# x spread two steps ahead, x products moved ahead of the rows, and a tanh with a three-slot scan

**Profile.** One profiled execution on the slowest core, in us unless ns is written; L12 is line 12 of the kernel. 1 busy time (PEld: TensorE's weight loads), 2 busy tenths in 40 slices (PEclk: granted clock), 3 DMA queues, 4 the chain that ended last, 5 costly groups with the idle time before them and its releaser, 6 DMA issues. The chain is left out here.

```text
span 516.5 us, 4578 instructions; the slowest of 8 cores (509.2 to 516.5 us)
## 1 busy us (share of the span) xinstructions
PE 317.0 (61%) x1417; PEld 229.8 (44%) x1417; DVE 453.1 (88%) x630; ACT 388.7 (75%) x771; POOL 106.5 (21%) x90
## 2 busy tenths in 40 slices
PE   0283782855562556874974956850982963489943
PEld 0273771745552543562652643640561641256513
DVE  0989898999995999999899899996896996897996
ACT  0089779887576899968888997983799899883860
POOL 0513114142114132132122131103114111000000
PEclk9997786996875786975986995975895896676966
DMA  8200000000000000000000000000000000000000
GB/s 230 82 1 1 0 1 0 0 1 1 0 2 0 0 1 1 1 0 0 1 1 0 1 0 1 2 0 0 0 1 1 1 1 0 20 1 0 1 0 20
DMA packets 2040, 4.85 MB, mean 9 GB/s; under 512 B 480, under 2 KB 1120, under 8 KB 1888
## 3 DMA queue, kind: packets, MB, share of 16 engines
q1 hardware_dynamic: 2016, 4.56, 3.1%
HBM read 4.30 MB, written 0.26 MB: 9 GB/s over the span
## 5 line engine op out<-in xcount | busy, mean ns | idle before, releaser
L540 ACT ACTIVATE x_links<-x_links 128x383 f32<-128x383 f32 x176 | 89.0, 521 | 12.4 <-POOL x_links L345 12.4
L384 PE MATMUL x_prod<-ones,bias_in 128*128 128x512 f32 x44 | 34.3, 780 | 96.4 <-POOL diag L261 69.2
L345 POOL TENSOR_SCALAR x_links<-x_links 128x1016 f32<-128x1016 f32 x22 | 35.0, 1590 | 202.4 <-DVE x_links L732 112.1
L742 DVE TENSOR_REDUCE h_sums<-h_links 128x8 f32<-128x3064 f32 x22 | 72.4, 3332 | 0.1
L440 PE MATMUL side<-hs_all,wT 128*128 128x512 f32 x96 | 54.1, 678 | 24.0 <-ACT gate L573 14.9
L384 PEld LDWEIGHTS x_prod<-ones,bias_in 128*128 128x128 f32 x44 | 10.9, 249 | 107.3 <-POOL diag L261 73.5
L508 ACT ACTIVATE x_grid_part<-x_prod 128x512 f32<-128x512 f32 x44 | 28.4, 650 | 30.7 <-PE x_prod L388 30.6
L732 DVE TENSOR_TENSOR_SCAN h_links<-keep,h_grid_part 128x1024 f32<-128x1024 f32 x22 | 49.3, 2275 | 1.9 <-ACT h_grid_part L508 1.9
L732 DVE TENSOR_TENSOR_SCAN x_links<-keep,x_grid_part 128x1024 f32<-128x1024 f32 x22 | 50.3, 2285 | 0.0
L508 ACT ACTIVATE h_grid_part<-h_prod 128x512 f32<-128x512 f32 x44 | 26.3, 599 | 23.9 <-PE h_prod L388 21.5
L515 ACT COPY x_links<-x_prod 128x512 f32<-128x512 f32 x44 | 38.0, 871 | 7.9 <-PE x_prod L395 7.1
(11 more groups left out here) (192 smaller groups left out, 979.0 us busy)
## 6 DMA issues: line engine op xcount, KB each, us to landing
hs_all<-in_xT_all SPq DMA_DIRECT2D x1, 2048.0 KB, 11.4
gate<-in_w_ffn SPq DMA_DIRECT2D x1, 576.0 KB, 12.6
gate<-in_x_rep SPq DMA_DIRECT2D x1, 352.0 KB, 3.5
gate<-in_wx_rep SPq DMA_DIRECT2D x1, 256.0 KB, 3.6
gate<-in_wh_rep SPq DMA_DIRECT2D x1, 256.0 KB, 4.8
xT_own<-in_xT_own SPq DMA_DIRECT2D x1, 256.0 KB, 12.8
x_own<-in_x_own SPq DMA_DIRECT2D x1, 256.0 KB, 2.6
out<-x_own SPq DMA_DIRECT2D x2, 128.0 KB, 1.8
```

The costliest lines, as they stand in the source:

```text
L345: nc.gpsimd.tensor_scalar(minus_slots(c)[:, rows, 0:P - 1], prefix_slots(c)[:, rows, 0:P - 1], -1.0, 1.0, ALU.mult, ALU.mult).then_inc(neg ...
L384: nc.tensor.matmul(out, bias_in[:, :], ones[:, :], start=True, stop=False)
L540: nc.scalar.activation(row, row, ACT.Copy, accum_out=sums[X][:, n:n + 1]).then_inc(x_rows_summed, 1)
L742: return v.tensor_reduce(sums[H][:, rows], links[H][:, rows, 0:CHAIN - 1], AX.X, ALU.add)
```

**Starting point.**

| | before |
|---|---|
| time, median of 3 (lowest to highest) | 518.04 us (516.09 to 518.55) |
| the profiled execution | 518.33 us, span of its slowest core 516.5 us |
| VectorE busy | 453.1 us, 88% of the span |
| ScalarE busy | 388.7 us, 75% |
| TensorE busy | 317.0 us, 61% |
| GpSimd busy | 106.5 us, 21% |
| rows of x on ScalarE (L540, 176) | 89.0 us and 35.3 us of reading the sums |
| scan of x prefixes, of h prefixes (L732, 22 each) | 50.3 us, 49.3 us |
| sums of h (L742, 22) | 72.4 us |
| scan of the tanh (L794, 11) | 34.0 us |
| TensorE idle ahead of the first bias matmul of a bank (L384) | 96.4 us, 69.2 of it until a diagonal from GpSimd |

**Task.**

```python
xw = einsum('ntd,dh->nth', x, Wx) + b                 # x: (128, 32, 128)
h_t = tanh(xw_t + h_{t-1} @ Wh)                       # 32 steps, h_0 = cond_1024
x_ffn = act_qdq(hs)                                   # 16-bit grid, scale from the largest |value| of all
up, gate = act_qdq(x_ffn @ dequant(w_up).T), act_qdq(x_ffn @ dequant(w_gate).T)   # 4-bit weights
sig = fixed_qdq_u16(sigmoid(gate))
gate = act_qdq(gate * sig)
o = act_qdq(gate * up)
return x + o @ dequant(w_down).T
```

**Modification.**

1. `diag` of x becomes two buffers that take turns; GpSimd spreads x for step t + 2 during step t, right behind both negations of x, and waits for products of x that are a step old.
2. GpSimd no longer computes anything for the tanh. Its cross-partition reductions (`share`) come behind the second negation.
3. In the tanh the eight correction terms are no longer entries of the long scan. Seven terms are written to `terms`, summed by two reductions into one entry, and the scan has three entries per coefficient: 16 x 11 x 3 = 528 elements instead of 1408. The two halves of the square are made on 16 elements, and four products are made by two instructions of 352 elements.
4. TensorE and ScalarE take the first two grid products of x for step t + 1 ahead of the rows of x of step t; the rest of x follows in the order low, grid, low, and side work stands ahead of each of them.
5. ScalarE sums four of the 16 rows of x between its grid copies of h.
6. The bias matmuls of three of the four banks of h are issued ahead of the wait for the diagonal of h.
7. The side tiles start one slot later (7 slots instead of 8). The early sigmoids of the last step stand behind all its gate tiles.
8. VectorE sums h ahead of scaling the states or the products.

```diff
-TERMS = 8
+SLOTS = 3
+TERMS = 7
-        TILE_SLOTS = range(GRID_SLOT + 1, SLOTS_PER_STEP - 1)
+        TILE_SLOTS = range(GRID_SLOT + 2, SLOTS_PER_STEP - 1)
...
-        diag = [sb(f"diag{c}", [P, G, OWN, K], F32R) for c in (X, H)]
+        diag = [[sb(f"x_diag{i}", [P, G, OWN, K], F32R) for i in range(2)], [sb("h_diag", [P, G, OWN, K], F32R)]]
...
+        def diagonal(c, u):
+            return diag[c][u % len(diag[c])]
...
+        ROWS_BESIDE_GRID = (0, 0, 1, 2, 4)
+        X_ORDER = ((1, HALVES[0]), (0, HALVES[1]), (1, HALVES[1]))
...
             def x_diagonal(u):
-                pool.wait_ge(low_sums[X], G * u)
-                pool.wait_ge(prefix_ready[H], PARTS * u)
-                spread(nc.gpsimd, X, f(x_piece[:, :, u, :]), slice(0, OWN)).then_inc(x_diag_ready, 1)
+                if u > 1:
+                    pool.wait_ge(low_sums[X], G * (u - 1))
+                spread(nc.gpsimd, X, u, f(x_piece[:, :, u, :]), slice(0, OWN)).then_inc(x_diag_ready, 1)
...
             for t in range(EXACT):
                 negate(X, t, 0)
                 pool.wait_ge(prefix_ready[H], PARTS * (t + 1))
+                negate(X, t, 1)
                 if t == TOKENS_STEP:
                     share(HS, 1, 1)
+                if t == 0:
+                    x_diagonal(1)
+                if t + 2 < EXACT:
+                    x_diagonal(t + 2)
                 if t == PEAK_STEP:
                     share(UP, 2, 2)
-                negate(X, t, 1)
-                if t + 1 < EXACT:
-                    x_diagonal(t + 1)
-                tanh_terms(t)
...
+                for g in range(G - 1):
+                    grid_bias(h_prod[:, g, :])
                 side_work(t, 0)
...
                 for g in range(G):
                     low_products(H, h_prod[:, g, :], g, t)
+                if more_x:
+                    for g in HALVES[0]:
+                        x_grid(t + 1, g)
                 slot = GRID_SLOT + 1
                 side_work(t, slot)
-                for half in HALVES:
-                    for part in (x_grid, x_low):
-                        for g in half:
-                            if more_x:
-                                part(t + 1, g)
-                            slot += 1
-                            side_work(t, slot)
+                for part, half in X_ORDER:
+                    for g in half:
+                        slot += 1
+                        side_work(t, slot)
+                        if more_x:
+                            (x_low if part else x_grid)(t + 1, g)
+                for slot in range(slot + 1, SLOTS_PER_STEP):
+                    side_work(t, slot)
...
                 for g in range(G):
                     copy_grid(H, h_prod[:, g, :], g, t)
+                    fold_x(t, ROWS_BESIDE_GRID[g], ROWS_BESIDE_GRID[g + 1])
...
-                fold_x(t, 0, OWN // 2)
-                fold_x(t, OWN // 2, OWN)
+                if more_x:
+                    for g in HALVES[0]:
+                        x_grid(t + 1, g)
+                fold_x(t, ROWS_BESIDE_GRID[-1], OWN // 2)
                 slot = GRID_SLOT + 1
                 side_work(t, slot)
+                fold_x(t, OWN // 2, OWN)
...
+            for n in range(NCH):
+                early_sigmoid(n)
...
                 guess = op(v.tensor_tensor_scan(guesses, sq, flat(coeff[:, :, :]), 0.0, ALU.mult, ALU.add))
-                v.tensor_copy(sq_f32r[:, :], sq).then_inc(sq_split, 1)
+                n_sq_high = op(v.tensor_copy(sq_split[:, 0, :], one_sq))
+                after(n_sq_high)
+                op(v.tensor_tensor(sq_split[:, 1, :], one_sq, f(sq_split[:, 0, :]), ALU.subtract))
...
+                for part in range(2):
+                    if part:
+                        after(n_again)
+                        op(v.scalar_tensor_tensor(out=term[6], in0=term[0], scalar=-1.0, in1=again[:, :],
+                                                  op0=ALU.mult, op1=ALU.subtract))
+                    n = op(v.tensor_tensor(
+                        terms[:, :, 1 + 2 * part:3 + 2 * part].rearrange("p (n j) e -> p n j e", j=NH),
+                        f(v_split[:, :, :]).rearrange("p e (n j) -> p n j e", j=NH),
+                        f(sq_split[:, part, :]).unsqueeze(2).unsqueeze(3).broadcast_to([P, OWN, NH, 2]), ALU.mult))
+                after(n)
+                for first, last in ((STARTS[0] + 1, STARTS[1]), (STARTS[1] + 1, NH)):
+                    n = op(v.tensor_reduce(correction[:, :, first:last],
+                                           terms[:, :, :].rearrange("p (n j) e -> p n j e", j=NH)[:, :, first:last, :],
+                                           AX.X, ALU.add))
+                after(n)
```

More of the change, by code:

```diff
@@ L169, in exact_and_plain @@
         cond_all = sb("cond_all", [P, P])
-        sq_low, high_high, product, back, again = (
-            sb(name, [P, OWN * NH]) for name in ("sq_low", "high_high", "product", "back", "again"))
+        back, again = (sb(name, [P, OWN * NH]) for name in ("back", "again"))
+        terms = sb("terms", [P, OWN * NH, TERMS])
         z = sb("z", [P, OWN])
@@ L180, in exact_and_plain @@
         coeff = sb("coeff", [P, OWN, NH])
[L181 to L184, removed]
+        factor = sb("factor", [P, OWN, NH, SLOTS])
+        addend = sb("addend", [P, OWN * NH + 1, SLOTS])
+        fma = sb("fma", [P, OWN, NH, SLOTS])
         v_split = sb("v_split", [P, 2, OWN * NH], F32R)
-        sq_f32r = sb("sq_f32r", [P, OWN * NH], F32R)
+        sq_split = sb("sq_split", [P, 2, OWN], F32R)
         DIV = 5
@@ L211, in exact_and_plain @@
         h_late_diag_ready = sem("h_late_diag_ready")
-        sq_split, v_high_split, v_low_split = sem("sq_split"), sem("v_high_split"), sem("v_low_split")
-        terms_ready = sem("terms_ready")
-        sq_low_ready, pool_terms = sem("sq_low_ready"), sem("pool_terms")
         grid_sums = [sem("x_grid_sums"), sem("h_grid_sums")]
@@ L256, in groups, with spread @@
             return bank.rearrange("p (g n k) -> p g n k", g=PAIR, k=K)
-        def spread(engine, c, quarters, rows):
+        def diagonal(c, u):
+            return diag[c][u % len(diag[c])]
+        def spread(engine, c, u, quarters, rows):
             shape = [P, G, rows.stop - rows.start, K]
             return engine.tensor_tensor(
-                diag[c][:, :, rows, :], mask[:, :].unsqueeze(1).unsqueeze(1).broadcast_to(shape),
+                diagonal(c, u)[:, :, rows, :], mask[:, :].unsqueeze(1).unsqueeze(1).broadcast_to(shape),
                 quarters.unsqueeze(3).broadcast_to(shape), ALU.mult)
@@ L292, in exact_and_plain @@
         sq = flat(factor[:, :, :, 0])
-        guesses = addend[:, 1:, TERMS - 2]
-        guesses_before = addend[:, 0:OWN * NH, TERMS - 2]
-        term = [addend[:, 1:, j] for j in range(TERMS)]
+        one_sq = factor[:, :, STARTS[0] + 1, 0]
+        correction = addend[:, 1:, 0].rearrange("p (n j) -> p n j", j=NH)
+        guesses = addend[:, 1:, 1]
+        guesses_before = addend[:, 0:OWN * NH, 1]
+        minus_guesses = addend[:, 1:, 2]
+        term = [terms[:, :, j] for j in range(TERMS)]
         @block.sync
@@ L346, in negate @@
                                         ALU.mult, ALU.mult).then_inc(negated[c], 1)
[L348 to L356, removed]
             def share(i, w, n):
@@ L367, in _, with diagonals, grid_bias, grid_products @@
                 pool.wait_ge(prefix_ready[H], PARTS * (t + 1))
+                negate(X, t, 1)
                 if t == TOKENS_STEP:
                     share(HS, 1, 1)
+                if t == 0:
+                    x_diagonal(1)
+                if t + 2 < EXACT:
+                    x_diagonal(t + 2)
                 if t == PEAK_STEP:
                     share(UP, 2, 2)
-                negate(X, t, 1)
-                if t + 1 < EXACT:
-                    x_diagonal(t + 1)
-                tanh_terms(t)
         @block.tensor
         def _(pe):
-            def diagonals(c, g, b):
-                return diag[c][:, g, bank_rows(b), :].rearrange("p n k -> p (n k)")
-            def grid_products(c, out, b):
+            def diagonals(c, u, g, b):
+                return diagonal(c, u)[:, g, bank_rows(b), :].rearrange("p n k -> p (n k)")
+            def grid_bias(out):
                 nc.tensor.matmul(out, bias_in[:, :], ones[:, :], start=True, stop=False)
+            def grid_products(c, out, b, u):
                 for g, s in in_bank(b):
-                    nc.tensor.matmul(out[:, s], st_all[c][:, g, :], diagonals(c, g, b), start=False, stop=False,
+                    nc.tensor.matmul(out[:, s], st_all[c][:, g, :], diagonals(c, u, g, b), start=False, stop=False,
                                      skip_group_check=True)
@@ L394, in low_products @@
                     for st in (st_hh, st_hl, st_ll):
-                        last = nc.tensor.matmul(out[:, s], st[c][:, g, :], diagonals(c, g, b), start=False,
```

(69 more changed lines are left out.)

**After the run.** The edit saved 3.6% of the run time.

The changed kernel takes 498.91 us (median of 4, 498.47 to 499.46) against 518.29 us before (median of 4, measured together): a ratio of 0.9636, 95% interval 0.9607 to 0.9664, or 19.4 us less.

The account below looks back on a forecast made before the run. VectorE was taken to set the pace where the change acts. Tanh 14 us, rows of x 3 and scan and peak waits 2 sum to 19, so 518 - 19 = 499 us, between 489 and 509.

Parts of the forecast that it names:

- 14 us for the tanh: VectorE's tanh: 1.4 us less a step, 15 us over eleven steps, of which the last step's may be lost: 14.
- 3 for rows of x that end earlier: ScalarE's rows of x: they end only 0.8 us earlier, which helps the few steps that wait for them, 3 us.
- 1 to 2 for the scans and the shared peak: Scan waits and the wait for the shared peak, hidden behind the h sums: 1 to 2 us gained.
- nothing for the diagonal: TensorE's waits: the early diagonal removes them, but mostly beside a busy ScalarE, so no further gain.
- What is cut from VectorE's tanh comes off the step directly: VectorE's step: it sets the pace, so a shorter tanh shortens each step by the full cut, 1.4 us.
- as long as ScalarE keeps up: Condition on the tanh saving: ScalarE must keep pace; VectorE waited only 15.3 us in all for its rows of x.
- two additions of the bias: The ends of one step of 37.26 us on VectorE, which was not idle before either; basis for VectorE setting the pace.
- The early diagonal takes TensorE's waits away, but mostly beside a busy ScalarE: no further gain: Diagonal of x made earlier: TensorE waits less, yet ScalarE is mostly busy then, so nothing is added to the sum.
- The loss behind the last step: End of the last step: its tanh saving may be lost to ScalarE's sigmoids in one block, 15 us becoming 14.
- The forecast way to lose: ScalarE, with tiles in seven slots and x products first, finishes x two us late each step: about 523 us; slower 0.04.

**Why the prediction was right in its sum and wrong in its parts.**

The prediction was 499 us, and 498.91 us were measured. Its sum was 14 us for the tanh, 3 for rows of x that end earlier, 1 to 2 for the scans and the shared peak, nothing for the diagonal. The time agrees to 0.1 us, and that is luck: the tanh gave 8 us less than forecast, the order of the work around the shared peaks 8 us more, and the two cancelled. One after the other, the medians go from 518.9 us to 512.8 with the new tanh alone, to 509.05 with the new x schedule added (the order and place of all work for x), and to 498.91 with the two new orders added.

**The main cause of the measured outcome is the place of two instructions in two queues.** In the two steps that share a peak, GpSimd's cross-partition reduction stood ahead of the second negation of the x prefixes. It waited up to 15.09 us for the peak, and after it GpSimd took 6.88 us more to begin the negation; ScalarE's rows of x waited 8.57 us for that and VectorE 5.53 us for the rows. With the reduction behind the negation, and VectorE's sums of h ahead of the scaling, step 3 went from 40.4 to 32.9 us and step 8 from 44.5 to 36.5. With both orders put back the kernel takes 509.05 us instead of 498.91, so they carry about 10 of the 19.4 us. The prediction gave the wait for the shared peak, with that for the scans, "1 to 2 us", and no term to the move of the reductions behind the negation. One or two microseconds fit VectorE's own wait for the reduced peak, 0.3 and 0.6 us in the kernel before, and not what stood behind the reduction in GpSimd's queue. The line that told it was ScalarE's first group on the page before, whose idle time is put down to a negation on GpSimd, 12.4 us (two waits, the longer one 8.6):

```profile
L540 ACT ACTIVATE x_links<-x_links 128x383 f32<-128x383 f32 x176 | 89.0, 521 | 12.4 <-POOL x_links L345 12.4
```

**"What is cut from VectorE's tanh comes off the step directly" failed.** The cut itself was under-sized, 1.4 us a step forecast and 1.9 measured (from the split of the square to the end of the scan 8.21 us before, 6.29 after). But with the new tanh alone the kernel took 512.8 us, 5 to 6 us less, where 14 were forecast. The condition was "as long as ScalarE keeps up", and the wait that took the saving is for TensorE: before the change VectorE already waited 9.8 us in seven steps for the quarters of h, the small matmuls at the start of a step, which stand behind the x products in TensorE's queue. With the shorter tanh that wait grew to 23.1 us. The argument rested on two additions of the bias before which VectorE had no wait; the wait at the other end of the step, on the same engine, was left out.

**"The early diagonal takes TensorE's waits away, but mostly beside a busy ScalarE: no further gain" held beside the old orders and failed beside the new ones.** The x schedule (diagonal, order of the x products, rows beside the grid copies, bias matmuls) took 3.8 us off the kernel with the new tanh and the old orders, near the 3 us forecast for the rows, and 10.4 us, about 6 by the medians of the dies, off the one with the new orders. With the old x schedule and the new orders the diagonal for the next step came 7.37 us behind the first of the two reductions, TensorE idled 15.41 us, and the step after it took 49.76 us. Behind the second reduction, which has its diagonal ahead of it, nothing was lost. So where a reduction stands ahead of a diagonal it pushes it back, and the diagonal spread two steps ahead bears that; whether the other order on GpSimd would have done as well was not run. The single parts of the x schedule were not run apart.

**What was given back.** The loss behind the last step was seen but sized only as the tanh's 1.4 us of that step; it was 3.9 us, and the sigmoids put back between the gate tiles returned 2.5 us of it (496.38 us). Step 0 was not in the sum: its x grid products, which now stand ahead of the rows on ScalarE, need the first diagonal from GpSimd, and at that point it isn't ready. The timeline of the changed kernel has TensorE's start on it, ScalarE's copy, and VectorE's wait for the rows behind that copy, 6.38 us where it was 1.75:

```profile
46.17 0.79 PE L380 MATMUL x_prod<-ones,bias_in 128*128 128x512 f32 x1 [7.08 <-POOL x_diag L261]
...
47.85 0.60 ACT L517 ACTIVATE x_grid_part<-x_prod 128x512 f32<-128x512 f32 x1 [3.84 <-PE x_prod L387]
...
56.06 0.23 DVE L761 TENSOR_SCALAR xw<-x_sums,b_col 128x16 f32<-128x16 f32 x1 [6.38 <-ACT x_links L550]
```

The bias of step 0 was added 2.8 us later than before. The forecast way to lose, tiles packed into fewer slots so that x comes late in every step, didn't happen: steps 4 to 7, which carry the tiles, are 0.4 to 2.9 us shorter.

**What to carry to other kernels.**

An instruction that waits for another engine holds everything behind it in its queue, so ask of each wait what stands behind it, and read the wait at the consumer: here VectorE's own wait for the reduced peak was 0.6 us, and the step became 8 us shorter. When an engine at 88% is made faster, look for its waits at every point of the loop, the end and the start, before counting the saving; here two thirds of it became a wait for another engine's queue. Two reorderings can be worth nothing apart and 10 us together, so an ablation is read as a table of pairs, not as a list of parts.

**What the runs showed of the hardware.**

**GpSimd stood idle for about 6 us before a cross-partition reduction, and for about 7 us behind it.** In the changed kernel the reduction started 6.30 us after GpSimd was free (5.79 in step 3), as idle time that nothing released, and the diagonal behind the one of step 3 started 6.83 us after it; in the kernel before, the negations started 7.08 and 6.88 us behind it. Over all runs it is 5.8 to 6.3 us on the way in and 6.7 to 7.7 on the way back. When GpSimd had long been waiting at the reduction before the peak came, as before the change in step 8, it began 0.2 us after the peak was ready: what the way in costs passed during the wait. The Trainium skill says on the page GPSIMD Engine Reference, section Instruction dispatch, that the first call to a freshly loaded kernel pays an IRAM load of about 6 us that no instruction of the profile shows; the trace agrees in size for the way in, with 5.79 us, but shows as much, 6.30 us, again before the second reduction; that a load is the cause is shown by no run here.

**A VectorE instruction with two inputs in SBUF took seven times as long while GpSimd spread a diagonal.** In step 4 of the changed kernel the late diagonal fell into the tanh. The timeline:

```profile
164.44 4.14 POOL L261 TENSOR_TENSOR x_diag<-mask,x_piece 128x2048 fp32r<-128x2048 f32 x1 [6.83 <-issue]
...
165.06 3.94 DVE L805 TENSOR_TENSOR terms<-v_split,sq_split 128x352 f32<-128x352 f32 x1
...
169.27 0.54 DVE L805 TENSOR_TENSOR terms<-v_split,sq_split 128x352 f32<-128x352 f32 x1
```

The same instruction takes 0.54 us four microseconds later; this one ended only behind the diagonal. It cost step 4 some 3.4 us, and is a reason why that step gained 0.4 us only. The instruction ahead of it, of 176 elements and also with two inputs, began 0.31 us after the diagonal and kept its usual 0.48 us, so the rows don't settle which of the two engines gets in first. The large sums of h on VectorE, with one input, kept their 3.33 us beside diagonals of the same size. The Trainium skill says on the page SBUF — State Buffer, section SBUF: two separate sides, that the port pair shared by the two engines is an exclusive lock: an instruction of VectorE with two SBUF inputs and one of GpSimd that reads SBUF block each other for the whole instruction. The trace agrees, with 3.94 us against 0.54. The tanh of before fits it on a small scale: its first product of 176 elements took 0.95 us beside the GpSimd terms that the change took away, and one of that size now takes 0.49 us. An instruction with one input wasn't always spared: the change of sign of 176 elements took 0.71 us beside those terms and takes 0.29 without them.
